# Attention denominators turned onto their queries' partitions by small DMAs instead of TensorE

## What was changed

The rows of denominators in `dens` go to `dent`, with queries on partitions, by 16 DMAs of one row of 128 floats each (4 heads by 4 groups of 128 queries), issued by SyncE; each writes 4 bytes to each of 128 partitions. The inversion reads `dent` at step 16 instead of PSUM at step 12. `turn` waits for the copy of the denominators only and moves from step 15 to step 12. The normalisation and what follows it move one step later. The last half still uses TensorE. The copy to `dens` now waits for the DMAs of the half before.

```diff
-    AT_TAKE, AT_TOTAL, AT_DENS, AT_DEN = 1, 8, 10, 11
-    AT_INVERT, AT_TURN, AT_NORM = 12, 15, 16
-    AT_PROJ, AT_X1, AT_STAT = (18, 20, 23, 25), (22, 27), 29
+    AT_TAKE, AT_TOTAL, AT_DENS, AT_TURN = 1, 8, 10, 12
+    AT_INVERT, AT_NORM = 16, 17
+    AT_PROJ, AT_X1, AT_STAT = (19, 21, 24, 26), (23, 28), 30
...
+        dent = sb("dent", [P, TW, HALF, 1], F32, c)
+        den_in = sem("den_in", c)
...
+                def turn_dens(hf):
+
+                    sp.wait_ge(dens_copied, hf + 1)
+                    if hf:
+                        sp.wait_ge(den_rec, hf)
+                    for j in range(HALF):
+                        for t in range(TW):
+                            sp.dma_start(dent[:, t, j, :], dens[j * D:j * D + 1, t * P:(t + 1) * P].rearrange("a (p b) -> a p b", b=1)).then_inc(den_in, 16)
...
                     if n:
+                        turn_dens(2 * n - 1)
                         sp.wait_ge(proj_ps, TW * n)
                         load_x(n)
                         sp.wait_ge(x1_ready, 2 * n)
                         store_x1(n - 1)
-                    if n + 1 < NW:
-                        for f in range(2):
+                    for f in range(2):
+                        if f:
+                            turn_dens(2 * n)
+                        if n + 1 < NW:
...
                 def turn(hf):
-                    pe.wait_ge(den_rec, hf + 1)
+                    if hf < LAST:
+                        pe.wait_ge(dens_copied, hf + 1)
+                    else:
+                        pe.wait_ge(den_rec, hf + 1)
...
-                    if t == AT_DEN:
-                        denominators(hf)
...
                     if hf:
-                        s.wait_ge(den_ps, hf)
+                        s.wait_ge(den_in, 16 * HALF * TW * hf)
...
                 def invert(hf):
-                    v.wait_ge(den_ps, hf + 1)
-                    v.reciprocal(rden[:], ps[:, bank(hf % 2), 0:TW * HALF].rearrange("p (t j a) -> p t j a", t=TW, j=HALF)).then_inc(den_rec, 1)
+                    if hf:
+                        v.wait_ge(att_ready, TW * hf)
+                    if hf < LAST:
+                        v.wait_ge(den_in, 16 * HALF * TW * (hf + 1))
+                        v.reciprocal(rden[:], dent[:]).then_inc(den_rec, 1)
+                    else:
+                        v.wait_ge(den_ps, 1)
+                        v.reciprocal(rden[:], ps[:, bank(hf % 2), 0:TW * HALF].rearrange("p (t j a) -> p t j a", t=TW, j=HALF)).then_inc(den_rec, 1)
```

## What the kernel has to compute

```python
q, k = _l2norm(q), _l2norm(k)
attn = jnp.einsum('bhsd,bhtd->bhst', q, k) * temperature[None]
attn = jax.nn.softmax(attn, axis=-1)
out = jnp.einsum('bhst,bhtd->bhsd', attn, v)
out = out.transpose(0, 2, 1, 3).reshape(b, c, h, w)
out = jnp.einsum('oc,bchw->bohw', w_proj, out)      # x + out, then layer norm and
                                                    # a feed-forward layer of 8 experts, top 2
```

## The kernel as it stood

| what | value |
|---|---|
| median of 3 runs | 1895.25 us |
| the profiled execution | 1897.12 us, span 1895.3 us, mean granted clock 0.937 |
| TensorE, matmuls | busy 1726.0 us, 91% |
| VectorE | busy 1439.7 us, 76% |
| ScalarE | busy 1265.5 us, 67% |
| GpSimd | busy 294.0 us, 16% |
| software DMA queue (the accumulating DMAs) | 34.5% of 16 engines |
| hardware DMA queue | 11.0% of 16 engines |
| one stretch of 62 us in the attention, from 646 us | TensorE 61.59, VectorE 59.72, ScalarE 61.48 us busy, clock 1.00, DMA share 0.59 |
| the next stretch of 62 us, with four projections | TensorE 61.59, VectorE 55.42, ScalarE 57.68 us busy, clock 1.00, DMA share 0.60 |

### One profiled run, no edit

How to read it: one execution, slowest core, us unless ns; L and a number is a source line. 1 busy time by engine, 2 the same in 40 slices (tenths; PEclk the granted TensorE clock), 3 DMA queues, 4 the chain that set the end, 5 groups by cost and what they waited for, 6 DMA issues and landing times. The chain is left out here.

```text
span 1895.3 us, 43823 instructions
## 1 busy us (share of the span) xinstructions
PE 1726.0 (91%) x17390; PEld 866.9 (46%) x17391; DVE 1439.7 (76%) x1547; ACT 1265.5 (67%) x1624; POOL 294.0 (16%) x325
## 2 busy tenths in 40 slices
PE   6997799999999999999999999863589999999994
PEld 3444233433433334334333343363457666766761
DVE  6667699999899899998998999748945544555456
ACT  2666699999999999999999999542422222222222
POOL 7111100101011001010110010000022233223320
PEclk9999799999999999999999999855599999999995
DMA  3564565665665655656656565395011111111117
GB/s 112 160 182 128 176 135 120 132 146 123 137 136 126 140 121 132 146 124 137 134 125 143 120 135 135 68 360 182 2 35 42 39 39 42 42 39 39 42 36 269
DMA packets 82562, 221.66 MB, mean 117 GB/s; under 512 B 11053, under 2 KB 49149, under 8 KB 67953
## 3 DMA queue, kind: packets, MB, share of 16 engines
q0 software_dynamic: 27072, 152.31, 34.5%
q1 hardware_dynamic: 55344, 67.26, 11.0%
HBM read 70.50 MB, written 25.56 MB: 51 GB/s over the span
## 5 line engine op out<-in xcount | busy, mean ns | idle before, releaser
L667 ACT ACTIVATE Pb<-ps 128x1024 f32<-128x1024 f32 x732 | 704.3, 1191 | 27.3 <-PE ps L534 23.8
L750 DVE TENSOR_TENSOR sums<-sums,Pb 128x2048 f32<-128x2048 f32 x276 | 632.5, 2292 | 50.2 <-ACT Pb L667 25.1
L534 PE MATMUL ps<-Q,K 98*32 98x512 f16 x8192 | 573.9, 382 | 25.8 <-PEq L139 17.7
L534 PEld LDWEIGHTS ps<-Q,K 98*32 98x32 f16 x8192 | 187.3, 95 | 516.0 <-issue 232.3
L550 PE MATMUL ps<-Pb,V 128*32 128x512 f32 x2928 | 379.1, 593 | 0.0
L667 ACT ACTIVATE late<-ps 128x1024 f32<-128x1024 f32 x292 | 291.9, 1192 | 10.0 <-PE ps L534 9.0
L1178 ACT ACTIVATE hT<-ps 128x512 f16<-128x512 f32 (+1 forms) x142 | 61.9, 487 | 339.9 <-PE ps L1130 339.9
L1123 PE MATMUL ps<-WX,xt 128*128 x1704 | 271.6, 308 | 10.6 <-issue 8.7
L750 DVE TENSOR_TENSOR sums<-sums,late 128x2048 f32<-128x2048 f32 x108 | 247.5, 2292 | 19.8 <-ACT late L667 10.4
L1206 DVE TENSOR_TENSOR hT<-ps,hT 128x512 f16<-128x512 f32 (+1 forms) x142 | 72.6, 553 | 192.5 <-ACT hT L1178 192.5
L1123 PEld LDWEIGHTS ps<-WX,xt 128*128 128x128 f16 x1704 | 146.9, 97 | 131.3 <-issue 29.9
(11 more groups left out here) (213 smaller groups left out, 1466.8 us busy)
## 6 DMA issues: line engine op xcount, KB each, us to landing
dsums<-Pb POOLq DMA_DIRECT2D x67, 1024.0 KB, 7.3
dsums<-late POOLq DMA_DIRECT2D x29, 1024.0 KB, 7.3
sums<-dsums POOLq DMA_DIRECT2D x15, 1024.0 KB, 7.3
wst<-in_w POOLq DMA_DIRECT2D x16, 682.0 KB, 5.9
WX<-in_w SPq DMA_DIRECT2D x16, 682.0 KB, 12.5
Y<-expert_out SPq DMA_DIRECT2D x16, 512.0 KB, 7.9
K<-kl SPq DMA_DIRECT2D x96, 64.0 KB, 2.0
Q<-q_dram SPq DMA_DIRECT2D x168, 32.0 KB, 1.9
```

The lines of the kernel that those rows point to most:

```text
L534: m = pe.matmul(ps[r * D:(r + 1) * D, score_banks(h) + b], K8[0:KR, f * HALF + j, t * P + r * D:t * P + (r + 1) * D], Q8[0:KR, f, j, :], s ...
L667: s.activation(Pb[i % NP][:, 2 * a:2 * a + 2], ps[:, at:at + 2], ACT.Exp).then_inc(expd, 1)
L750: v.tensor_tensor(sums[:, hf % 2], sums[:, hf % 2], Pb[i % NP], ALU.add).then_inc(v_sum, 1)
```

## A guess before measuring

TensorE was taken to pace halves with projections, ScalarE and VectorE the others, all near their limit. 32 us lost against 7 gained gave 1895 + 25 = 1920 us; predicted 1918 us, range 1882 to 1965.

## On the chip

Slower: a run takes 6.8% more time than it did.

The changed kernel takes 2023.27 us (median of 4 runs, 2022.23 to 2025.85) against 1895.7 us before; the ratio is 1.0678, 95% interval 1.0662 to 1.0693. The forecast was 1918 us, at most 1965.

What follows compares the result with a forecast made beforehand.

Steps and rivals of the forecast that it cites:

- TensorE's saving: In the attention, taking four small products off TensorE gains 1 us in each of 7 halves with projections: 7 us.
- The issue time: On SyncE, 16 small DMAs issue in about 8.1 us, scaled from 12 in 6.06 us; last value arrives just in time.
- The packet price: On the 16 DMA engines, small packets cost the queue's mean of 60 ns each, 7.7 us of every engine.
- take turns with the large ones and land late: On the DMA engines, small packets alternate with large ones, land some 5 us late, and VectorE stands at the inversion.
- The contention branch: On the DMA engines, small packets push the accumulating chain, whose buffers are wanted again within 1 to 2 us of landing.
- Halves with projections hide most of it: In the attention, halves with projections hide most of the delay; the 8 others pass on about 4 us each: 32 us.

## Review

### Why the prediction was wrong

**The main cause.** VectorE does its instructions in order: in one half it stood from 724.5 to 738.0 us at the inversion and did none of its additions. Placed at step 16, the inversion of the denominators makes it stand until all 16 small DMAs have landed: 136.0 us in 15 halves, 11.4 to 13.5 us in those without projections and 4.2 to 5.7 us in those with them. This wait makes the loss. Without the DMAs the changed kernel takes 1884.5 us in place of 2023.3, a difference of 138.7 us; with the DMAs kept and the inversion moved from step 16 to 24 it takes 1909.5 us and no inversion waits; with the rows sent in fewer pieces VectorE waits 69.8 us and the kernel takes 1942.7 us (on a chip where the kernel before takes 1892.95), 58.2 above the one without DMAs.

**How the wait becomes time.** It does not pass on one for one, and that 138.7 is so near to 136.0 is in part chance. Against the kernel without DMAs, which has the same matmuls, TensorE stood 102.6 us longer and was busy 35.6 us longer. The second part is the clock, which the forecast did not have: TensorE stood 6.00 us in one half, its granted clock fell from 1.00 to 0.50 (2.4 to 1.2 GHz), and it stayed there for 6.8 us, in which 8 matmuls took 1.92 us in place of 1.03. Such a fall followed every one of the 15 stalls. TensorE worked 73.9 us at the lower level before the last half, and half of that is 37 us, close to the 35.6. In the kernels whose inversions do not wait there is no such fall between 213 us and the last half. No run keeps the stall and leaves out the fall of the clock, so the two parts are told apart by TensorE's busy time alone.

**TensorE's saving came as forecast.** The forecast gave the four products 7 us, 1 us in each of the 7 halves with projections and little elsewhere. The change without DMAs was 10.9 us faster than before (ratio 0.994, 0.9924 to 0.9957). In its trace each of these 7 halves took 64.8 us in place of 65.8, and the 7 whole halves without projections together 1.4 us less. ScalarE's waits for scores fell from 31.3 to 23.0 us between 250 and 1160 us, which is about the same sum. Another 3.1 us of the difference between the two traces lie before the first copy of the denominators (at 286.6 us before, at 283.5 without the DMAs), where none of the products runs; what made them is not shown.

**The issue time was the first step that failed.** SyncE issued 12 query loads in 6.06 us, and from this the forecast took 8.1 us for the 16 small DMAs. In the changed kernel they took 16.4 to 20.9 us, much as in the kernel before with the DMAs added unread. The query loads' price did not carry over: 32 rows of 1 KB are not 128 pieces of 4 bytes beside a running accumulation. The inversion could therefore run only some 22 to 26 us after the copy of the denominators had begun. VectorE was ready for it after 12.9 us in a half without projections and after 17.8 us in one with them.

**The packet price was wrong too, in the other direction.** The forecast took the queue's mean of 60 ns for every packet, and so 7.7 us of every engine in a half. Adding the DMAs unread to the kernel before raised the queue's share from 11.0% to 12.1% for 34,560 packets: 9.7 ns each (8.3 by the changed kernel's own share), some 1.4 us of every engine in a half. What the small DMAs lacked was therefore not engine time.

**The large transfers made them late, and this part of the forecast held.** It said that the small packets would take turns with the large ones and land late. Without the accumulating DMAs the same small ones took the same share of the engines, landed in 2.1 us in place of 5.2, and 16 were issued in 10.1 to 12.4 us. The Trainium skill, "DMA: Bandwidth & Descriptors", section "Queues, rings and completion order", has each engine go round-robin between its queues, a packet at a time. The landing times agree with that; no run here shows the turns themselves, nor what holds SyncE between two issues.

**The contention branch was not the cause.** The forecast's second branch, that the small packets push the accumulating chain, was tried by itself: with all the DMAs running and none read, the kernel took 1898.5 us against 1895.4, 3.1 us more (ratio 1.0022, 1.0010 to 1.0033). ScalarE did wait 34.3 us for accumulating DMAs in the changed kernel and 5.5 us in that one, over the whole span. Most of those waits therefore arise only together with the stalls; why was not tried by itself.

**"Halves with projections hide most of it" was the costliest step.** The forecast let a stall of 5 us pass with 4 us in 8 halves and vanish in 7, and reached 1920 us (the figure put down was 1918). The stalls were 4.2 to 13.5 us, and no half hid them. From one copy of the denominators to the next, a half without projections grew from 60.4 to 68.9 us and one with them from 65.8 to 74.9 us. In the first kind the 7 buffers fill and ScalarE stops (5.97 us in one such half). VectorE then works without a pause and carries the rest of its delay into the next half, where it came to the inversion some 5 us later after the copy. There TensorE does its projections in order between the scores, so it stood 36.6 us in all for the late normalisation in the 7 halves, and ScalarE behind it (5.41 us in one of them). Against the trace without the DMAs, the 7 halves with projections lost 72.9 us, where the forecast had none, and the 8 others 65.8 us, where it had 32. Forecast: 32 us lost. Measured: 138.7 us, the lower clock included.

### What to carry to other kernels

A step taken off a busy engine and given to DMAs brings a wait into the order of the engine that reads the result; its price here went with the lateness of the last landing, once in each of the 15 halves, and not with the DMAs' share of the engines. Price the landing from DMAs of the same shape beside the same running transfers, and place the reader after it: here 1.05 us of TensorE in a half was exchanged for a wait of VectorE of 136.0 / 15 = 9.1 us. Count what the other engines lose behind that wait too, TensorE's clock with it (35.6 us more busy time for the same matmuls). Where the reader cannot be placed later without crowding other work (with the inversion at step 24 the kernel was 25.0 us slower than without the DMAs, some 21 of them in the halves with projections, and 14.2 us slower than before), leave the small turn where it was.

### What the hardware showed that was not expected

- A row of 512 bytes sent to 128 partitions is 144 packets in the records, and the same row sent to one partition is 32, not one. Subtracting the 128 pieces leaves 16 in the first case.
- Sixteen issues of such DMAs on SyncE took 16 to 21 us beside accumulating DMAs of 1 MB and 10 to 12 us without them, although a packet takes only about 9.7 ns of an engine.
- Issue time fell far less than the packets: 32 in place of 144 for each DMA still took 13.1 to 16.5 us for 16.
- While TensorE stood for 6.00 us its granted clock fell from 1.00 to 0.50, and it came back after 6.8 us, though TensorE had been at work again for 4.7 us by then. In the 15 halves with a stall this came to 95.6 us at the lower level, in 73.9 of which TensorE worked.
